# A graph network on one core: the lead of the row gathers over the alphas starts small and rises

### What does this kernel compute?

```python
def _transformer_conv(x, src, dst, qw, qb, kw, kb, vw, vb, sw, sb):
    N = x.shape[0]
    H, D = (HEADS, HIDDEN)
    q = (x @ qw + qb).reshape(N, H, D)
    k = (x @ kw + kb).reshape(N, H, D)
    v = (x @ vw + vb).reshape(N, H, D)
    scale = 1.0 / jnp.sqrt(jnp.float32(D))
    alpha = jnp.einsum('ehd,ehd->eh', q[dst], k[src]) * scale
    m = jax.ops.segment_max(alpha, dst, num_segments=N)
    ex = jnp.exp(alpha - m[dst])
    denom = jax.ops.segment_sum(ex, dst, num_segments=N)
    w = ex / (denom[dst] + 1e-16)
    agg = jax.ops.segment_sum(w[:, :, None] * v[src], dst, num_segments=N)
    return agg.mean(axis=1) + x @ sw + sb
...
h = _transformer_conv(x, src, dst, q1_w, q1_b, k1_w, k1_b, v1_w, v1_b, s1_w, s1_b)
h = h + x @ lin1_w + lin1_b
out = _transformer_conv(h, src, dst, q2_w, q2_b, k2_w, k2_b, v2_w, v2_b, s2_w, s2_b)
out = out + h @ lin2_w + lin2_b
...
x = _layernorm(x + _L0_gnn_ref(x, edge_index, ...), axis=-1)
```

### Which lines change?

The constant lead of 24 becomes one that depends on the chunk: 6 at chunk 0, one more per four chunks, up to 24 in layer one (from chunk 72 on) and up to 14 in layer two (from chunk 32 on).

```diff
-LEAD = 24
+LEAD, LEAD_FIRST, LEAD_RISE = (24, 14), 6, 4
...
-                    if c > LEAD:
-                        pool.wait_ge(S["alpha_ready"], l * STEPS + c - LEAD)
+                    lead = min(LEAD[l], LEAD_FIRST + c // LEAD_RISE)
+                    if c > lead:
+                        pool.wait_ge(S["alpha_ready"], l * STEPS + c - lead)
```

### What does the profiler show before the change?

How to read it: one execution, slowest core, us unless ns; L and a number is a source line. 1 busy time by engine, 2 the same in 40 slices (tenths; PEclk the granted TensorE clock), 3 DMA queues, 4 the chain that set the end, 5 groups by cost and what they waited for, 6 DMA issues and landing times.

```text
span 1177.1 us, 33819 instructions
## 1 busy us (share of the span) xinstructions
PE 960.9 (82%) x6752; PEld 772.5 (66%) x6752; DVE 971.1 (83%) x5154; ACT 837.4 (71%) x2738; POOL 754.3 (64%) x801
## 2 busy tenths in 40 slices
PE   6678878787878788889886887878888888888786
PEld 4446667576767676678853566667676767676676
DVE  6898888788888889889777686878788888888886
ACT  4567758696868788697355465768687868697766
POOL 7567777777777777730067777777777777777000
PEclk9779999899999999899896988999999999899998
DMA  5223233232223233210123232223233332222001
GB/s 162 57 74 88 83 80 90 75 87 80 82 80 91 71 90 82 74 50 2 34 81 90 71 91 71 80 82 80 80 85 82 85 81 81 75 87 72 2 1 55
DMA packets 51520, 87.13 MB, mean 74 GB/s; under 512 B 16269, under 2 KB 24739, under 8 KB 51331
## 3 DMA queue, kind: packets, MB, share of 16 engines
q0 software_dynamic: 25024, 51.30, 16.0%
q10 hardware_dynamic: 17216, 27.80, 8.2%
q1 hardware_dynamic: 9091, 5.89, 1.7%
HBM read 81.58 MB, written 3.34 MB: 72 GB/s over the span
## 4 chain that ended last, share of the span: by engine, by line
PE 28%; DVE 25%; issue 16%; DMA 16%; POOL 7%; DVEq 3%; ACT 3%; ACTq 0%; POOLq 0%; SPq 0%
PE ps L793 15%; DMA gathered<-h_rows,src_e 12%; PE ps L781 10%; DVE junk L1076 10%; DVE acc L1107 7%; POOL gathered L452 7%; DMA gathered<-in_x,src_e 4%; ACT whot L591 2%; DVEq L1076 1%; DVEq L1107 1%; PE ps L893 1%; DVE hot_t L1067 1%; DVE max_b L1147 1%; PE ps L877 1%; DVE apart L1087 1%
## 5 line engine op out<-in xcount | busy, mean ns | idle before, releaser
L793 PE MATMUL ps<-gathered,whot 128*128 x3328 | 561.3, 296 | 76.7 <-ACT whot L591 49.7
L591 ACT ACTIVATE whot<-apart,below 128x128 f32<-128x128 bf16 x1664 | 562.0, 389 | 69.8 <-PE ps L793 58.8
L793 PEld LDWEIGHTS ps<-gathered,whot 128*128 128x128 f32 x3328 | 453.8, 199 | 147.3 <-issue 115.0
L781 PE MATMUL ps<-table,hot_t 128*128 x2496 | 443.0, 288 | 93.2 <-SPq L396 36.2
L1076 DVE SCALAR_TENSOR_TENSOR junk<-ps,gathered 128x129 f32<-128x129 f32 x1664 | 412.6, 286 | 109.5 <-PE ps L781 68.2
L452 POOL DMA_INDIRECT gathered<-in_x,src_e x391 | 375.9, 961 | 132.5 <-issue 48.8
L452 POOL DMA_INDIRECT gathered<-h_rows,src_e x391 | 374.5, 958 | 119.1 <-issue 47.8
L1107 DVE TENSOR_TENSOR acc<-ps,acc 128x258 f32 x832 | 351.9, 423 | 45.5 <-PE ps L793 30.9
L781 PEld LDWEIGHTS ps<-table,hot_t 128*128 128x128 bf16 x2496 | 251.7, 101 | 176.0 <-issue 136.0
L575 ACT ACTIVATE apart<-col_b,ndl_e 128x128 bf16<-128x128 bf16 x742 | 287.4, 388 | 0.0
L1076 DVE DVE_READ_ACCUMULATOR junk<-ps,gathered 128x1 f32 x1664 | 135.9, 82 | 0.0
(11 more groups left out here) (188 smaller groups left out, 560.9 us busy)
## 6 DMA issues: line engine op xcount, KB each, us to landing
dl_bc<-local_dst_rows ACTq DMA_DIRECT2D x102, 256.0 KB
gathered<-in_x,src_e POOLq DMA_INDIRECT x391
gathered<-h_rows,src_e POOLq DMA_INDIRECT x391
h_rows<-table SPq DMA_DIRECT2D x6, 256.0 KB, 2.3
out<-x_rows SPq DMA_DIRECT2D x6, 256.0 KB
dl_bc<-local_dst_rows SPq DMA_DIRECT2D x2, 256.0 KB
table<-in_L_gnn_q_w ACTq DMA_DIRECT2D x2, 128.0 KB, 3.0
table<-in_L_gnn_k_w ACTq DMA_DIRECT2D x2, 128.0 KB, 4.0
```

Of the source, the lines that this page charges most:

```text
L591: last = nc.scalar.activation(whot[:, c % UN, h, :], apart[:, c % UN, :], ACT.Exp, scale=FAR, bias=below[:, j % 2, h, o:o + 1])
L781: last = nc.tensor.matmul(bank_t[n % NB][:, 0:CW], hot_t[:, n // BC % 2, t % BC, :], table[:, bass.ds(b, 1), part, :].rearrange("p o c -> ...
L793: last = nc.tensor.matmul(bank_u[n % NB][:, h * C1:(h + 1) * C1], whot[:, c % UN, h, :], gathered[:, bass.ds(slot, 1), :].rearrange("p o c ...
```

### How fast was the old version?

| what | value |
|---|---|
| time, median of 3 runs | 1177.74 us (1174.78 to 1181.87) |
| profiled execution, its own time | 1179.1 us |
| its span | 1177.1 us |
| TensorE matmuls busy | 960.9 us, 82% |
| VectorE busy | 971.1 us, 83% |
| ScalarE busy | 837.4 us, 71% |
| GpSimd busy | 754.3 us, 64% |
| gathers of layer one, first and last start | 6.2 and 511.6 us |
| gathers of layer two, first and last start | 594.4 and 1086.8 us |
| mean of a gather's busy time on GpSimd | 961 ns (layer one), 958 ns (layer two) |

### What happened to the run time?

Slower: a run takes 1.4% more time than it did.

The kernel takes 1195.31 us after the change (median of 8 runs, 1193.26 to 1198.9) against 1179.51 us before (median of 8 runs, 1174.78 to 1181.87): 15.8 us slower by the medians. The ratio of the runs is 1.0145, with a 95% interval of 1.0124 to 1.0167; it goes by all runs and not by the two medians, and the interval stands for 14.6 to 19.7 us. The profiled execution has a span of 1195.0 us, 17.9 us over that of before. No engine executes more matmuls, vector or gather instructions than before. VectorE, ScalarE and GpSimd are busy for at most 2.5 us more, TensorE for 11.3 us more at a mean granted clock of 0.923 in place of 0.931, but the busy share of each fell by about a point: what grew is mostly idle time.

A forecast was written before the change was run, and what follows sets the result against it. Gathers not issued early stay missing in layer one, since GpSimd, vector and tensor engine have no rate in hand. 1177.7 + 15 for late gathers - 4 for a lighter start gave about 1188 us, 8 times in 10 within 1176 to 1197.

The forecast's parts named there:

- The count of missing gathers: Layer one at 60 us: 8 alphas done let only 18 gathers go where 33 were issued, 15 fewer, which stay missing.
- 3 of the 15 were to spare: Layer one at 200 us: gathers 7 chunks ahead, alphas need 3 to 5, so about 12 missing gathers reach the steps.
- the term: Layer one: about 12 missing gathers reach the steps at 1.27 us each, 15 us more, not won back later.
- I take 2 to 4 us: Start of layer one: gathers 9 to 18 no longer share transfers with the weights, whose bias TensorE awaits 3.8 us; gain 2 to 4 us.
- 0 to 1 us: Layer two: steps follow gathers closely, gap under 14 nearly throughout, so neither 6 nor 14 should hold much; 0 to 1 us.
- The way to the other side: Preparation 6 us or more shorter, steps after 60 us bound by tensor and vector engine: about 1171 us; faster by over 0.5%: 0.13.

### Why the prediction had the sign and the mechanism right and the size too small

The forecast was 1188 us with a range of 1176 to 1197 us; measured were 1195.31 us against 1179.51 us. It said slower, for this reason: the first alphas come late, a small lead holds GpSimd until they do, and the gathers that are not issued in that time are missing for the rest of layer one.

**The main cause.** That is what happened. With the lead beginning at 6, 20 gathers are issued at 60 us where 33 were. A gather takes GpSimd 1.25 us from start to start, and 391 of them fill 489 us, almost the whole of the main loop of layer one (its gathers ran from 6.2 to 511.6 us before). After 60 us GpSimd ran without a pause to catch up in, 111 gathers in 140 us and 110 before, so the steps waited: the chain from 60 to 260 us lies in gathers, from issue to landing, for 34.9%, before for 5.7%, and layer one ended 18.6 us later in the trace. When 14 chunks of layer one were filled with zeros in place of gathered, with the lead as in the change, 142 chunks were supplied at 200 us, as before (143; in the change 130), and the kernel took 1179.75 us, as long as before the change; the same filling took only 3.8 us from the kernel before. With a lead that begins at 12, in layer one alone, 6 gathers were missing and the kernel took 7.6 us more.

**The count of missing gathers: right.** It was worked out as 15: with 8 alphas done at 60 us, and gather c waiting for c - 6 - c/4 of them, 18 gathers go in place of 33. The trace shows 13, 20 in place of 33.

**The step "3 of the 15 were to spare": not supported.** It compared 7 chunks of distance between gathers and steps at 200 us with 3 to 5 in the start of layer two, where the steps follow the gathers, and took the difference as a reserve. After the change, with the steps held by the gathers, 130 gathers stand at 200 us against 126 steps, about chunk 124: again 6 or 7 chunks, so that distance was no sign of a reserve. Nor is it a fixed need: at 120 us the changed kernel had issued 67 gathers and done 64 steps (before the change 80 and 66):

```profile
0.00:120.00 120.00, 65.21 (x67) 0.89 0.31 86
0.00:120.00 120.00, 31.81 (x256) 0.89 0.31 86
```

(Gathers alone, then alpha instructions alone, four to a step.) The time says the same: with 3 of 13 to spare, 10 gathers at 1.25 us would have cost 12.5 us, which is below the interval of 14.6 to 19.7 us. By the medians each missing gather cost 15.8 / 13 = 1.22 us, nearly its full 1.25 us. By luck the two errors, 2 gathers too many and 3 to spare, cancel: the term came out as 15 us, and 13 x 1.25 = 16 us is what the time shows.

**The step that failed: "I take 2 to 4 us" for a lighter start.** The idea was that fewer early gathers would let the weights land sooner, and the sum took the full 4 us off. The runs show nothing gained in its place. In the profile of the change TensorE's wait for the bias of k was 3.1 us and the first alpha started at 28.3 us, before 3.8 and 29.8 us; but the kernel with the 14 chunks filled, whose start is just as light (19 gathers and 92 GB/s in the first 60 us, before 33 and 107), waited 4.0 us and started at 29.8 us, as before:

```profile
PE ps L721 <- DMA bk<-in_L_gnn_k_b: 4.0, 1, 4.0
L1091 DVE SCALAR_TENSOR_TENSOR junk<-ps,gathered x1664: 254/285/296, 29.8 to 1101.6; 128x129 f32<-128x129 f32 x185
```

In that kernel the gathers were no longer missing, so a lighter start could have shown in the time; it took 1179.75 us against 1179.27 us before, with an interval from 2.2 us faster to 1.9 us slower. Without the 4 us the sum would have been 1193 us. A further 1.8 us is that the kernel before has a median of 1179.51 us over eight runs and had 1177.74 us over three.

**Layer two, "0 to 1 us" because the steps follow the gathers too closely for the lead to hold: right.** It took 582.6 us, and 583.3 us before; with the new lead in layer two alone the ratio is 0.9994 (0.9975 to 1.0013).

**The way to the other side,** a faster kernel at about 1171 us, needed a preparation that becomes 6 us shorter and steps that aren't bound by late gathers. Neither came: the first alpha was 1.5 us earlier in one profile and no earlier in another with as light a start, and 34.9% of the chain lay in gathers.

### What carries over to other kernels?

When an engine needs nearly the whole loop for its share of the work (here 391 gathers of 1.25 us in a loop of some 505 us), what it gets done before its consumers are up to speed is the only reserve there is: a throttle that seems harmless, since the consumers are slow at that moment, is paid back gather by gather later. So cost a change of a lead by counting what has been issued when the consumer gets going, and multiply by the producer's time for one. Don't take the distance between producer and consumer at one moment for a reserve: compare it with the distance at the same point of the loop in a run where the consumer does wait.

### What was not expected of the hardware?

While the steps were held by the gathers, the distance between the two wasn't fixed: 67 gathers against 64 steps at 120 us, 130 against 126 (about chunk 124) at 200 us. A landing takes 2.45 to 3.60 us from GpSimd's start in the chain, which is two to three gathers at 1.25 us; what makes up the rest wasn't tried. And a start with far fewer gathers sped up nothing that shows: with 92 GB/s in place of 107 in the first 60 us the first alpha came at 28.3 us in one kernel and at 29.8 us in another, and at 29.8 us before.
